# Row indices of the neighbours: products, sums and the cast moved from VectorE to GpSimd

### What is the reference?

```python
def _lap_mul(A, x):
    d = 1.0 / jnp.sqrt(jnp.sum(A, axis=-1))
    return d[:, None] * (A @ (d[:, None] * x))
z = jax.nn.leaky_relu(_lap_mul(A, x) @ W1 + b1, negative_slope=0.1)
sq = jnp.sum(z * z, axis=-1)
d2 = jnp.maximum(sq[:, None] + sq[None, :] - 2.0 * (z @ z.T), 0.0)
S = jnp.exp(-jnp.sqrt(d2 + 1e-10) / (2.0 * sigma))
ranks = jnp.argsort(jnp.argsort(-S, axis=-1), axis=-1)
S = jnp.where(ranks < k, S, 0.0)          # the 4 nearest rows of each row
out = _lap_mul(S + A, x) @ W2 + b2
return _layernorm(x + out, axis=-1)
```

### Which lines change?

GpSimd takes over, in the new `marked_rows`, the addition of the quarter's first column, the products of marks and candidates, the sum over 16 candidates (now four folding additions) and the cast to integers. VectorE keeps the two comparisons of a group, `place_marks`, after the MAX8 of the first and the fifth scan behind the group's end; `pick` is one buffer, so the second comparison waits until the first pair is folded. New waits on `nb_ready` guard `cand_f` and `nb_f`. The declaration of the two new semaphores is left out of the diff.

```diff
@@ -137,6 +137,9 @@
     pass2 = [(i, ib, jb) for i, ib in enumerate(rows2) for jb in range(ib + KEEP + 1, NB)]
     z_rows = list(range(LONE, NB)) + rows2
     FULL = NB - LONE
+    PAIR = [P, GT, 2, NC]
+    FOLDS = NC.bit_length() - 1
+    MARK_STEPS = 1 + 2 * (FOLDS + 1)
     row_end = {}
     for m, (i, ib, jb) in enumerate(pass2):
         row_end[i] = m
...
@@ -569,6 +574,27 @@
                     pool.tensor_tensor(ring_low[:, n % R2, cols], slot[:, cols], ahigh[:, cols].bitcast(F32),
                                        ALU.subtract).then_inc(alow_ready, 1)
 
+            def marked_rows(p, pair):
+
+                g, at = order[p], MARK_STEPS * p + 1 + pair * (FOLDS + 1)
+                if pair == 0:
+                    pool.wait_ge(grp_step, 3 * p + 3)
+                    pool.tensor_tensor(cand_f[:], cand_f[:], quarter_at[:].unsqueeze(1).to_broadcast([P, GT, NC]),
+                                       ALU.add).then_inc(row_step, 1)
+                    pool.wait_ge(row_step, MARK_STEPS * p + 1)
+                pool.wait_ge(marks_ready, 2 * p + pair + 1)
+                pool.tensor_tensor(pick[:], pick[:], cand_f[:].unsqueeze(2).to_broadcast(PAIR),
+                                   ALU.mult).then_inc(row_step, 1)
+                for fold in range(FOLDS):
+                    pool.wait_ge(row_step, at + fold + 1)
+                    n = NC >> fold + 1
+                    to = pick[:, :, :, 0:n] if n > 1 else nb_f[:, :, 2 * pair:2 * pair + 2].unsqueeze(3)
+                    pool.tensor_tensor(to, pick[:, :, :, 0:n], pick[:, :, :, n:2 * n], ALU.add).then_inc(row_step, 1)
+                if pair == 1:
+                    pool.wait_ge(row_step, at + FOLDS + 1)
+                    pool.tensor_copy(nb_all[:, g * GT * KNN:(g + 1) * GT * KNN],
+                                     nb_f[:].rearrange("p a b -> p (a b)")).then_inc(nb_ready, 1)
+
             LEAD = 3
             table_scan = {p: e for e, p in table_at.items()}
             pool.wait_ge(zl_done, NB)
@@ -578,6 +604,9 @@
             row_parts(0)
             for e in range(FIRST_SCAN - LEAD, SCANS):
                 for p in range(NG - 1):
+                    for pair in range(2):
+                        if e == group_ends[p] + 3 * (pair + 1):
+                            marked_rows(p, pair)
                     if p and e == group_ends[p] + 5:
                         row_weights(p)
                     if 1 <= p < NG - 2:
@@ -593,7 +622,9 @@
                     if in_parts(n) and e == scan_of_unit(n * TPB) - LEAD:
                         block_parts(n)
             row_weights(NG - 1)
+            marked_rows(NG - 1, 0)
             store_table(NG - 1)
+            marked_rows(NG - 1, 1)
 
 
             pool.wait_ge(gram_ready, 2 * SCANS)
@@ -1033,31 +1064,18 @@
                         d2_all[:, t + c * TPB:t + (c + 1) * TPB].unsqueeze(2).to_broadcast([P, TPB, D]), ALU.mult)
                 ins.then_inc(yw_done, 1)
 
-            ROW_STEPS = 8
-            PAIR = [P, GT, 2, NC]
-
-            def place_to_row(p, n):
-
-                g = order[p]
-                dve.wait_ge(grp_step, p * (ROW_STEPS + 2) + 3 + n)
-                if n == 0:
-                    dve.tensor_tensor(cand_f[:], cand_f[:], quarter_at[:].unsqueeze(1).to_broadcast([P, GT, NC]),
-                                      ALU.add).then_inc(grp_step, 1)
-                elif n == ROW_STEPS - 1:
-                    dve.tensor_copy(nb_all[:, g * GT * KNN:(g + 1) * GT * KNN],
-                                    nb_f[:].rearrange("p a b -> p (a b)")).then_inc(nb_ready, 1)
+            def place_marks(p, pair):
+
+                if pair == 0:
+                    dve.wait_ge(grp_step, 3 * p + 3)
+                    if p:
+                        dve.wait_ge(nb_ready, p)
                 else:
-                    pair, part = divmod(n - 1, 3)
-                    two = slice(2 * pair, 2 * pair + 2)
-                    if part == 0:
-                        dve.tensor_tensor(pick[:], iota_c[:].unsqueeze(1).unsqueeze(1).to_broadcast(PAIR),
-                                          top_f[:, :, two].unsqueeze(3).to_broadcast(PAIR), ALU.is_equal
-                                          ).then_inc(grp_step, 1)
-                    elif part == 1:
-                        dve.tensor_tensor(pick[:], pick[:], cand_f[:].unsqueeze(2).to_broadcast(PAIR),
-                                          ALU.mult).then_inc(grp_step, 1)
-                    else:
-                        dve.tensor_reduce(nb_f[:, :, two], pick[:], AX_X, ALU.add).then_inc(grp_step, 1)
+                    dve.wait_ge(row_step, MARK_STEPS * p + 1 + FOLDS + 1)
+                two = slice(2 * pair, 2 * pair + 2)
+                dve.tensor_tensor(pick[:], iota_c[:].unsqueeze(1).unsqueeze(1).to_broadcast(PAIR),
+                                  top_f[:, :, two].unsqueeze(3).to_broadcast(PAIR), ALU.is_equal
+                                  ).then_inc(marks_ready, 1)
 
             def add_product(chain):
 
@@ -1084,8 +1102,8 @@
                 dve.max(best, keys_of(e)).then_inc(knn_step, 1)
                 knn[0] += 1
                 found = knn[0]
-                if 0 < p and e >= group_ends[p - 1] and e - group_ends[p - 1] < ROW_STEPS:
-                    place_to_row(p - 1, e - group_ends[p - 1])
+                if p and e - group_ends[p - 1] in (0, 4):
+                    place_marks(p - 1, (e - group_ends[p - 1]) // 4)
                 if final:
                     dve.wait_ge(knn_step, found)
                     apart(dve)
@@ -1101,7 +1119,7 @@
 
             def distances(p):
 
-                g, at = order[p], p * (ROW_STEPS + 2)
+                g, at = order[p], 3 * p
                 half = slice((p % EARLY) * GT, (p % EARLY + 1) * GT)
                 if p > 0:
                     dve.wait_ge(r_ready, p)
@@ -1112,6 +1130,8 @@
                 dve.scalar_tensor_tensor(out=v_g[:], in0=topv[:, :, 0:KNN], scalar=-2.0, in1=sq,
                                          op0=ALU.mult, op1=ALU.add).then_inc(grp_step, 1)
                 dve.wait_ge(grp_step, at + 1)
+                if p > 0:
+                    dve.wait_ge(nb_ready, p)
                 dve.tensor_scalar(v_g[:], v_g[:], 0.0, EPS_D2, ALU.max, ALU.add).then_inc(v_ready, 1)
                 dve.tensor_copy(top_f[:], top_at[:, :, 0:KNN]).then_inc(grp_step, 1)
                 dve.tensor_copy(cand_f[:].rearrange("p t (q k) -> p t q k", k=KNN),
@@ -1143,9 +1163,8 @@
                 if e + 1 in group_ends:
                     distances(group_ends.index(e + 1))
 
-            for n in range(ROW_STEPS):
-                place_to_row(NG - 1, n)
-
+            for pair in range(2):
+                place_marks(NG - 1, pair)
 
             dve.wait_ge(gram_ready, 2 * SCANS)
             dve.sem_inc(gsum_done, 2)
```

More of the change, by code:

```diff
@@ L263, in gnn_resnorm @@
         grp_step = sem("grp_step")
+        marks_ready = sem("marks_ready")
+        row_step = sem("row_step")
         v_ready = sem("v_ready")
```

### Where does the old version spend its time?

The page is one execution under the profiler, slowest core; times in us unless marked ns, Lnnn a source line. Parts: engine busy times, 40 slices in busy tenths (PEclk is TensorE's granted clock), DMA queues, the critical chain, the costliest instruction groups (busy, mean ns, idle before and its releaser), DMA issues.

```text
span 2807.8 us, 23488 instructions
## 1 busy us (share of the span) xinstructions
PE 2566.0 (91%) x8068; PEld 1498.3 (53%) x8068; DVE 2104.3 (75%) x2265; ACT 1142.8 (41%) x1262; POOL 839.0 (30%) x655
## 2 busy tenths in 40 slices
PE   0467989999999999996899999999999999999988
PEld 0123434444445655554577776776767677444444
DVE  5888877666534867558999999999999999333356
ACT  0000000000002655447787888787887877000000
POOL 0000000000000000000555455455455544677770
PEclk9779899999999999999899999999999999999999
DMA  9999988776636455541244344444444444999984
GB/s 366 394 387 414 397 342 331 287 319 279 279 149 230 150 178 182 206 169 68 90 161 163 141 173 150 165 157 142 160 157 164 150 160 175 388 390 389 387 313 133
DMA packets 116981, 662.40 MB, mean 236 GB/s; under 512 B 14208, under 2 KB 31104, under 8 KB 41344
## 3 DMA queue, kind: packets, MB, share of 16 engines
q1 hardware_dynamic: 95776, 627.28, 58.7%
q0 software_dynamic: 10496, 25.18, 2.7%
q10 hardware_dynamic: 10592, 8.46, 0.9%
HBM read 652.48 MB, written 8.39 MB: 235 GB/s over the span
## 4 chain that ended last, share of the span: by engine, by line
PE 46%; issue 35%; POOL 8%; DVE 7%; ACT 3%; DMA 0%; DVEq 0%; POOLq 0%; ACTq 0%
PE pp L826 9%; PE pp L885 9%; POOL rows L608 8%; PE gb L812 7%; PE gb L814 7%; PE gb L813 7%; DVE cand L1084 3%; DVE cand_at L1096 2%; PE pp L880 2%; PE pp L881 2%; PE pp L879 2%; ACT y L671 1%; ACT gb L663 1%; ACT aggT L671 1%; PE gb L770 0%
## 5 line engine op out<-in xcount | busy, mean ns | idle before, releaser
L964 DVE TENSOR_TENSOR acc<-acc,ring 128x2048 f32<-128x2048 f32 x202 | 463.0, 2292 | 153.9 <-DMA ring<-adjb 152.0
L1084 DVE MAX8 cand<-y 128x8 f32<-128x2048 f32 x224 | 511.2, 2282 | 84.7 <-ACT y L671 84.0
L671 ACT ACTIVATE y<-gb 128x1024 f32<-128x1024 f32 x448 | 458.6, 1024 | 277.7 <-PE gb L814 244.7
L663 ACT ACTIVATE gb<-sqb 128x1024 f32<-128x1024 f32 x512 | 526.8, 1029 | 16.5 <-PE gb L841 0.3
L812 PE MATMUL gb<-zTh 128*128 128x512 f32 x1024 | 497.1, 485 | 36.4 <-ACT gb L663 36.4
L1096 DVE FIND_INDEX8 cand_at<-cand,y 128x8 uint32<-128x2048 f32 x224 | 511.7, 2284 | 0.3 <-issue 0.3
L885 PE MATMUL pp<-ring,ycur 128*128 128x512 f32 x912 | 430.6, 593 | 0.9 <-issue 0.9
L814 PE MATMUL gb<-zTh,zTl 128*128 128x512 f32 x1024 | 406.4, 397 | 0.0
L813 PE MATMUL gb<-zTl,zTh 128*128 128x512 f32 x1024 | 404.5, 395 | 0.0
L770 PE MATMUL gb<-ring,y 128*128 128x512 f32 x704 | 330.6, 625 | 51.5 <-ACT d_all L628 27.4
L569 POOL TENSOR_TENSOR ring_low<-ring,ahigh 128x1024 fp32r<-128x1024 f32 x144 | 344.8, 2395 | 11.6
(11 more groups left out here) (116 smaller groups left out, 2019.1 us busy)
## 6 DMA issues: line engine op xcount, KB each, us to landing
ring<-adjb SPq DMA_DIRECT2D x494, 1024.0 KB, 6.3
a_tail<-adjb SPq DMA_DIRECT2D x70, 1024.0 KB, 12.5
aggT<-adjb SPq DMA_DIRECT2D x26, 1024.0 KB, 12.6
xw_g<-xT POOLq DMA_DIRECT2D x8, 512.0 KB, 4.1
ycur<-x SPq DMA_DIRECT2D x8, 512.0 KB, 6.2
yw_table<-xw_g POOLq DMA_DIRECT2D x8, 512.0 KB, 4.1
rows<-yw_table,nb_all POOLq DMA_INDIRECT x256
out<-y_out ACTq DMA_DIRECT2D x7, 512.0 KB, 4.5
```

The source lines that it names most:

```text
L663: act.activation(gb[:, 2 * h:2 * h + 2, :].rearrange("p a b -> p (a b)"), sqb[:, cols], ACT.Copy).then_inc(seeded, 1)
L671: act.activation(keys_of(e)[:, h * HW:(h + 1) * HW], gb[:, 2 * h:2 * h + 2, :].rearrange("p a b -> p (a b)"), ACT.Copy).then_inc(half_read ...
L964: dve.tensor_tensor(acc[:], slots1[before] if k == 1 else acc[:], slots1[slot], ALU.add).then_inc(rows_added, 1)
L1084: dve.max(best, keys_of(e)).then_inc(knn_step, 1)
```

### How long did it take before?

| what | us |
|---|---|
| median of 3 runs | 2806.79 |
| the profiled execution's own time | 2809.63 |
| its span in the trace | 2807.8 |
| PE busy (TensorE) | 2566.0 (91%) |
| DVE busy (VectorE) | 2104.3 (75%) |
| ACT busy (ScalarE) | 1142.8 (41%) |
| POOL busy (GpSimd) | 839.0 (30%) |
| L569, POOL, low part of a block half, 128x1024, x144 | 344.8, 2.395 each |
| L608, POOL, gathers of the last stage, x256 | 246.1, 8% of the span on the chain that ended last |

### What happened to the run time?

Change in run time: +0.22%.

With the change the kernel took 2809.41 us (median of 20 executions, 2801.15 to 2813.44), beside 2801.73 us for the kernel before (20 executions, 2794.62 to 2810.93). The ratio is 1.0022 with a 95% interval of 1.0013 to 1.0031: by it the kernel is 6.2 us slower, 3.6 to 8.7 by the interval, while the two medians lie 7.7 us apart. It is slower beyond the uncertainty of the measurement, where 2800 us and more likely faster than slower was forecast. The forecast started from the median of three runs, 2806.79 us, which was 5 us above that of the 20.

A forecast was written before the change was run, and what follows sets the result against it. The prediction took VectorE and TensorE to be both at their limit in the scan stage. From 2806.8 us it subtracted 9.5 for the scan stage and added 2.5 for later gathers: 2799.8, about 2800 us, range 2785 to 2812.

The forecast's parts named there:

- the direction: Whole kernel: faster by over 0.3% at chance 0.39, within 0.3% at 0.46, slower at 0.15.
- The bottleneck and the saving on VectorE: Scan stage, about 1300 to 2400 us: VectorE and TensorE both at their limit; 25.1 us leave VectorE over seven groups.
- The gain of 9.5 us: Scan stage: 9 to 10 us back, from TensorE's idle time and the filling of the pipeline.
- The first part: Scan stage, 1400 to 2300 us: half of TensorE's remaining idle time of some 14 us comes back.
- The second part: Filling of the pipeline, at the start of the scan stage: two or three us come back.
- strongest case for the other side: Each group's end: GpSimd's small operations delay TensorE's block, VectorE waits for sums; 2 us a group, about 2818 us.
- The late start of the gathers, 2 to 3 us: Last group: VectorE's second comparison waits for GpSimd's first sums, so last table rows and gathers start 2 to 3 us later.
- the silent one: Last group: the sum counted only the later start of the gathers, 2.5 us, and no slower gathers.
- the 25 us that the prediction counted: Scan stage, VectorE, seven groups: products 9.4 us, sums 5.6, cast 6.3 and base addition 3.8 removed, together 25.1 us.

### Why was the prediction wrong?

**The main cause.** The kernel became 6.2 us slower because the last group's products and sums run on GpSimd directly ahead of its 256 gathers of the neighbours' rows, and those gathers are the greater part of the chain that ends the kernel. With the last group's work put back on VectorE and groups 0 to 6 left on GpSimd, the kernel took 2802.45 us, 0.9992 of the time before (0.9983 to 1.0001); with all eight groups on GpSimd 2809.41 us, 1.0022. So the last group is worth 0.3%, 7 us by the medians and 8 by the ratios; moved alone it made the kernel 0.15% slower, 4 us.

The measured 2809.41 us lies inside the stated range, 2785 to 2812 us; the direction was wrong. A gain of 7 us was forecast (2799.8 from 2806.8) and a loss of 6.2 measured. Two terms of the sum failed about equally: the gain in the scan stage, and the cost of the last group.

**The bottleneck and the saving on VectorE: right.** It was said that VectorE and TensorE are both at their limit in the scan stage, and that 25 us leave VectorE in seven groups. In all eight the four operations had taken 27.3 us, VectorE's busy time fell by 22.1, and ScalarE's wait for it went from 31.5 to 20.6 us.

**The gain of 9.5 us: too large by four times.** It was made up of half of TensorE's remaining idle time from 1400 to 2300 us, 7 us, and of 2 to 3 us in the filling of the pipeline. The kernel with groups 0 to 6 moved gave 0.9992, 2.2 us, and its interval just reaches 1. Its scan stage took 1487.8 us, beside 1487.5 to 1491.8 in the three traces with these groups on VectorE.

The first part held, somewhat smaller: TensorE's idle time from 1400 to 2300 fell by 5 us (14.0 to 9.0). From the start of the 65th MAX8 over the keys to that of the last it took 998.0 to 998.8 us in the three traces with these groups on VectorE and 993.1 to 993.5 us in the seven with them on GpSimd.

The second part had the wrong sign. In the first group GpSimd is preparing block halves when VectorE wants its sums, and VectorE stood still for 3.5 us. The stretch from the first scores to the last MAX8 of the first two groups grew by 2 us (479.5 from 477.5). The prediction had named this, sums stuck behind a 7 us block, as its strongest case for the other side and for every group; it happened in the first alone. The timeline of GpSimd in the kernel after:

```profile
1349.14 1.03 POOL L572 CAST ahigh<-ring 128x1024 fp32r<-128x1024 f32 x1
1350.25 2.38 POOL L574 TENSOR_TENSOR ring_low<-ring,ahigh 128x1024 fp32r<-128x1024 f32 x1
1352.59 0.46 POOL L582 TENSOR_TENSOR w<-w,quarter_at 128x128 f32<-128x128 f32 x1
1353.12 0.74 POOL L586 TENSOR_TENSOR pick<-pick,w 128x256 f32<-128x256 f32 x1
```

VectorE's comparison started at 1355.45 us, as soon as those sums were done. The trace with group 0 back on VectorE has a scan stage 6.4 us shorter, more than these 3.5 us. Of it 4.6 us lie between the 61st and the 65th MAX8 (23.5 us, where all seven traces with group 0 on GpSimd took 28.0 to 28.2). But the kernel before took 26.8 us there in one trace and 22.1 in the other, so group 0 cannot be given all of it.

**The late start of the gathers, 2 to 3 us: right, and too little.** It measured 2.8 us (20.3 instead of 17.5 us behind ScalarE's table load), and a late start does reach the end: with 8.5 us of idle powers ahead of the sums the gathers started 10.2 us later still, the part behind the scan stage grew by 8.8 us, and the timed kernel by 0.2%.

The step that failed is the silent one, that the last group costs nothing but this delay: the slower gathers had no term in the sum. With the last group's sums put behind the store of the last table rows, so that the first gather came as early as before, the ratio was still 1.0016. And with the last group on VectorE and the same operations run for nothing on GpSimd the kernel took 2806.28 us instead of 2802.45. In both, a gather takes 971 ns in the mean instead of 956, and from the first gather to the end it was 407.4 and 406.9 us, instead of 403.4.

**The sum.** By the timed runs: -2.2 us for groups 0 to 6 and +8.4 for the last. Of the 8.4 about 3.9 are the slower gathers (the ratio with the operations run for nothing, 1.0006, less 0.9992) and 2.8 the late start. The remaining 1.7 us are within the intervals, and so open. How the 8.4 divide is known only roughly: the kernel with the last group's sums behind the store has no late start either, and its 1.0016 would put 6.7 us on the slower gathers.

The traces give the last group less, 4.2 us (424.9 against 420.7 us behind the scan stage). The first gather is 2.9 us later, the 256 gathers are busy 3.2 us longer (248.0 against 244.8 us), and 1.6 us of this are taken up in the pauses that GpSimd makes in the series, the second of which shrank from 6.2 to 4.7 us. These pauses are no waits for VectorE's sums: each ends 1.7 us after rows have landed. Why the timed runs show some 3 to 4 us more than the traces is open.

### What carries over to other kernels?

Before work moves to an engine that is idle on average, look at what that engine does last: if it then issues the chain that ends the kernel, even 5 us of small operations there can cost more than 20 us taken from a busy engine give back. Here it was right to move the steady groups and would have been better to leave the last one where it was; whether the first one, which falls into the filling, is better left too, the runs do not decide (0.9991 and 0.9992). And where two engines are both 96 to 98% busy, what a relief of one is worth is bounded by the idle time of the other: 5 of TensorE's 14 us came back.

### What was not expected of the hardware?

- GpSimd's indirect DMAs got slower by 1.5% (mean 956 to 958 ns in four kernels, 956 and 961 in the two traces of the kernel before, and 969 to 971 ns in the five others; the medians 944 to 947 and 952 to 955) according to what GpSimd had computed just before the series, and stayed so for all of its 330 us. An addition, two products, eight sums and a cast did it; a lone cast, or waits and semaphore additions, did not. What in GpSimd changes is open. The Trainium skill (DMA: Bandwidth & Descriptors, section SWDGE vs HWDGE vs iDMA) says that GpSimd computes the descriptors of such DMAs in software; the trace agrees in that each gather keeps GpSimd busy for about 0.95 us, but neither says why the time should depend on earlier operations.
- The scan stage took between 1487.7 and 1487.9 us in all seven traces with groups 0 to 6 on GpSimd, and 1487.5, 1491.4 and 1491.8 us in the three with them on VectorE: the same instructions, 4 us apart. Between the two traces of the kernel before, 3.9 of the 4.3 us lie in VectorE's four small operations at the end of the second group: they took 4.6 us in one and 0.8 us in the other. In the slow one they ran beside GpSimd's work on a block half, in the other just before it. The cast `top_f` in the first trace, GpSimd's subtraction beside it, and the same cast in the second trace:

```profile
1378.31 2.37 DVE L1116 CAST top_f<-top_at 128x32 f32<-128x32 uint32 x1
1378.22 2.41 POOL L569 TENSOR_TENSOR ring_low<-ring,ahigh 128x1024 fp32r<-128x1024 f32 x1
```
```profile
1376.17 0.17 DVE L1116 CAST top_f<-top_at 128x32 f32<-128x32 uint32 x1
```

So a small operation of VectorE could last as long as the one of GpSimd beside it. No run isolates this, but it means that a part of the 25 us that the prediction counted was such waiting and not work: a product alone takes 0.41 us, and the mean that was summed is 0.67.
